# Combination of the first experts, layer norm and relational table as one stage over groups of node tiles

### Which function is being tuned?

```python
y_tok = ybuf[idx, pos_g] * (prb * kept)[:, None]
y = y_tok.reshape(B, L, D)
y = jnp.nan_to_num(y, nan=0.0, posinf=10000.0, neginf=-10000.0)
...
x = x + y[0]
xn = (x - mean(x)) / sqrt(var(x) + 1e-5)
xt = jnp.einsum('ni,rio->rno', xn, W0)      # 8 relations
msg = jax.nn.relu(xt[edge_type, src] + b0)  # gathered by edge, then summed by dst
```

### What does the change do?

The two stages become one, `combine_table_stage`, over six groups of 2, 3, 5, 5, 5 and 5 tiles. GpSimd issues all gathers with a semaphore for each tile; ScalarE does the weighing and the layer norm's scaling (VectorE before), and the high part of the transposed tile straight from PSUM (through ACC on ScalarE and GpSimd before). VectorE's work on a group (replacements, addition, statistics, in all 19 operations and one per tile) is cut into steps that are dealt out by length between the bias additions of the group before, in all its tiles but the last. The replacement takes five passes: three comparisons with a second operation, an addition, and one copy under a mask. TensorE transposes tile t+1 after the first of the four products of tile t. `combine_stage` keeps only the second use, with unchanged operations.

```diff
+    CUTS = (0, 2, 5, 10, 15, 20, NT)
...
+            sizes = [3 * m] * 3 + [5 * m] * 3 + [6] * m + [3] * 13
+            done = 0
+            while done < len(sizes) and sum(sizes[:done]) * 5 * (n - 1) < sum(sizes) * (5 * j + slot + 1):
+                done += 1
+            return done
...
+        @block.scalar
...
+            weigh(0)
+            weigh(1)
+            root(0)
+            normal(0)
+            act.wait_ge(s_ld, 48)
+            for k in range(KD):
+                nc.scalar.activation(w_hi[:, k], w[:, k], ACT.Copy).then_inc(s_whi, 1)
+            high(0)
+            for q in range(NG):
+                for t in range(CUTS[q], CUTS[q + 1]):
+                    for r in range(R2):
+                        act.wait_ge(s_bias, t * R2 + r + 1)
+                        nc.scalar.activation(rows[:, t % 2, r, :], rows[:, t % 2, r, :], ACT.Relu).then_inc(s_relu, 1)
+                        if q + 1 < NG and (t - CUTS[q], r) == rooted(q):
+                            root(q + 1)
+                        if r == 0 and t + 1 < NT:
+                            high(t + 1)
+                    if t == CUTS[q] and q + 2 < NG:
+                        weigh(q + 2)
+                    if q + 1 < NG and t == CUTS[q + 1] - 2:
+                        normal(q + 1)
...
+        @block.tensor
...
+            turn(0)
+            pe.wait_ge(s_wlo, KD)
             for t in range(NT):
...
+                pe.wait_ge(s_xl, t + 1)
                 for r in range(R2):
-
-                    pe.wait_ge(s_add, t * R2 + (r + 1))
+                    if t > 0:
+                        pe.wait_ge(s_bias, (t - 1) * R2 + r + 1)
                     for k in range(KD):
                         for x, m in ((x_lo, w_hi), (x_hi, w_lo), (x_hi, w_hi)):
...
                     ins.then_inc(s_mm, 1)
-
-            rounds(pe, products)
+                    if r == 0 and t + 1 < NT:
+                        turn(t + 1)
...
+                if k == 0:
+                    dve.wait_ge(s_wr, b)
+                    ins = dve.tensor_scalar(hole, r, 0.0, 0.0, ALU.mult, ALU.not_equal)
+                elif k == 1:
+                    ins = dve.tensor_scalar(high_in[:, 0:n], r, 3.4028234e38, 1.0e4, ALU.is_gt, ALU.mult)
+                elif k == 2:
+                    ins = dve.tensor_scalar(low_in[:, 0:n], r, -3.4028234e38, -1.0e4, ALU.is_lt, ALU.mult)
+                elif k == 3:
+                    ins = dve.tensor_tensor(low_in[:, 0:n], low_in[:, 0:n], high_in[:, 0:n], ALU.add)
+                elif k == 4:
+                    ins = dve.copy_predicated(r, hole, low_in[:, 0:n, :])
+                elif k == 5:
+                    ins = dve.tensor_tensor(x, x, r, ALU.add)
...
+            for k in range(ops(0)):
+                chain(0, k)
             for k in range(KD):
                 dve.wait_ge(s_whi, k + 1)
                 dve.tensor_tensor(w_lo[:, k], w[:, k], w_hi[:, k], ALU.subtract).then_inc(s_wlo, 1)
...
+            dve.wait_ge(s_ld, 48)
+            lower(0)
+            for q in range(NG):
+                done = 0
+                for t in range(CUTS[q], CUTS[q + 1]):
+                    for slot in range(5):
+                        if slot == 2:
+                            if t + 1 < NT:
+                                lower(t + 1)
+                        else:
+                            r = slot if slot < 2 else slot - 1
+                            if r == 0 and t >= 2:
+                                dve.wait_ge(s_st[t % 2], 16 * (t // 2))
+                            dve.wait_ge(s_mm, t * R2 + r + 1)
+                            nc.vector.tensor_tensor(rows[:, t % 2, r, :], ps[r][:], b2[:].rearrange("p r d -> p (r d)"), ALU.add).then_inc(s_bias, 1)
+                        while done < due(q, t - CUTS[q], slot):
+                            chain(q + 1, done)
+                            done += 1
```

More of the change, by code:

```diff
@@ L2178, in _, with combine_stage @@
             rounds(dve, results)
-def combine_stage(nc, g, which):
-    pre = f"cb{which}_"
+def combine_stage(nc, g):
+    pre = "cb_"
     GT = 5
@@ L2187, in combine_stage @@
     with ExitStack() as ctx:
-        sb = lambda n, s, d=F32: ctx.enter_context(nc.sbuf_tensor(pre + n, s, d))
-        bad = sb("bad", [P, GT, D], I32)
-        low = sb("low", [P, 3, D])
         s_g = [g.sem(f"{pre}gather{k}") for k in range(NG)]
@@ L2194, in combine_stage @@
         rows = (g.Z, g.Y)
-        filled = g.YB[0:NE * B0 if which == 0 else NB1 * B1, :]
+        filled = g.YB[0:NB1 * B1, :]
         @block.gpsimd
@@ L2199, in _ @@
             for t in range(NT):
-                for k in range(which + 1):
+                for k in range(2):
                     pool.indirect_dma_start(rows[k][:, t, :], None, filled, bass.IndirectOffsetOnAxis(g.gslot[:, k, t:t + 1], axis=0)).then_inc(s_g[t // GT], 16)
@@ L2205, in _ @@
             step = Steps(dve, s_dve)
-            if which == 0:
-                for j, v in enumerate((0.0, 1.0e4, -1.0e4)):
-                    step(dve.memset(low[:, j, :], v))
             for q in range(NG):
-                dve.wait_ge(s_g[q], 16 * GT * (which + 1))
+                dve.wait_ge(s_g[q], 16 * GT * 2)
                 sl = slice(q * GT, (q + 1) * GT)
                 x = g.X[:, sl, :]
-                for k in range(which + 1):
+                for k in range(2):
                     r = rows[k][:, sl, :]
                     step(dve.tensor_tensor(r, r, bcast(g.wgt[:, k, sl], 2, D), ALU.mult))
[L2216 to L2223, removed]
                     step(dve.tensor_tensor(x, x, r, ALU.add))
@@ L2228, in _, with combine_table_stage @@
         def _(sp):
[L2229 to L2244, removed]
+            for q in range(NG):
+                sp.wait_ge(s_x, q + 1)
+                full = GT if q < NG - 1 else GT - 1
+                sp.dma_start(g.out[q * GT * P:(q * GT + full) * P, :].rearrange("(t p) d -> p t d", p=P), g.X[:, q * GT:q * GT + full, :]).then_inc(s_out, 16)
+            sp.dma_start(g.out[(NT - 1) * P:N, :], g.X[0:LAST, NT - 1, :]).then_inc(s_out, 16)
+            sp.wait_ge(s_out, 16 * (NG + 1))
+def combine_table_stage(nc, g):
+    CUTS = (0, 2, 5, 10, 15, 20, NT)
+    NG = len(CUTS) - 1
     R2 = NREL // 2
     with ExitStack() as ctx:
-        sb = lambda n, s, d=F32: ctx.enter_context(nc.sbuf_tensor(pre + n, s, d))
+        sb = lambda n, s, d=F32: ctx.enter_context(nc.sbuf_tensor("ct_" + n, s, d))
         w = sb("w", [P, KD, NREL, D]); w_hi = sb("w_hi", [P, KD, NREL, D], F32R); w_lo = sb("w_lo", [P, KD, NREL, D], F32R)
@@ L2250, in rgcn_table_stage @@
         rows = sb("rows", [P, 2, R2, 2 * D])
[L2251 to L2255, removed]
@@ L2256, in rgcn_table_stage @@
-        s_turn = g.sem(pre + "turn"); s_whi = g.sem(pre + "w_hi"); s_wlo = g.sem(pre + "w_lo"); s_xl = g.sem(pre + "x_lo")
-        s_st = [g.sem(f"{pre}st{k}") for k in range(2)]
-        block = ctx.enter_context(nc.Block())
[L2260 to L2265, removed]
+        bad = sb("bad", [P, 5, D], I32)
+        high_in = sb("high_in", [P, 5, D]); low_in = sb("low_in", [P, 5, D])
@@ new lines, in combine_table_stage @@
+        off = sb("off", [P, NT])
+        ps_t = [ctx.enter_context(nc.psum_tensor(f"ct_t{k}", [P, 512], F32)) for k in range(2)]
+        ps = [ctx.enter_context(nc.psum_tensor(f"ct_p{k}", [P, 512], F32)) for k in range(R2)]
+        s_ld = g.sem("ct_load"); s_whi = g.sem("ct_w_hi"); s_wlo = g.sem("ct_w_lo")
+        s_g = [g.sem(f"ct_gather{t}") for t in range(NT)]
+        s_wr = g.sem("ct_weighed"); s_ch = g.sem("ct_chain"); s_var = g.sem("ct_var"); s_sq = g.sem("ct_sqrt"); s_nr = g.sem("ct_scales")
@@ new lines, in combine_table_stage, with ops, due @@
+        s_ln = g.sem("ct_ln"); s_tr = g.sem("ct_turned"); s_xh = g.sem("ct_x_hi"); s_xl = g.sem("ct_x_lo")
+        s_mm = g.sem("ct_products"); s_bias = g.sem("ct_bias"); s_relu = g.sem("ct_relu")
+        s_st = [g.sem(f"ct_stored{k}") for k in range(2)]
+        block = ctx.enter_context(nc.Block())
+        def ops(q):
+            return 19 + CUTS[q + 1] - CUTS[q]
+        def due(q, j, slot):
+            if q + 1 == NG:
+                return 0
+            n, m = CUTS[q + 1] - CUTS[q], CUTS[q + 2] - CUTS[q + 1]
+            sizes = [3 * m] * 3 + [5 * m] * 3 + [6] * m + [3] * 13
[3 more added lines that the diff above has]
+            return done
@@ new lines, in rooted, with _ @@
+        def rooted(q):
+            n = CUTS[q + 1] - CUTS[q]
+            var = 6 + CUTS[q + 2] - CUTS[q + 1] + 7
+            return next((j, (0, 1, 1, 2, 3)[slot]) for j in range(n) for slot in range(5) if due(q, j, slot) >= var)
+        @block.sync
+        def _(sp):
+            for k in range(KD):
+                sp.dma_start(w[:, k], g.rW0[:, k * P:(k + 1) * P, :].rearrange("r p o -> p r o")).then_inc(s_ld, 16)
+            sp.dma_start(b2[:], bcast(g.rb0, 0, 2).partition_broadcast(P)).then_inc(s_ld, 16)
```

(114 more changed lines are left out.)

### Where does the old version spend its time?

How to read it: one execution, slowest core, us unless ns; L and a number is a source line. 1 busy time by engine, 2 the same in 40 slices (tenths; PEclk the granted TensorE clock), 3 DMA queues, 4 the chain that set the end, 5 groups by cost and what they waited for, 6 DMA issues and landing times. The chain is left out here.

```text
span 3016.6 us, 36862 instructions
## 1 busy us (share of the span) xinstructions
PE 1716.8 (57%) x9758; PEld 1186.2 (39%) x9758; DVE 1518.4 (50%) x4439; ACT 925.0 (31%) x2310; POOL 1401.2 (46%) x1479
## 2 busy tenths in 40 slices
PE   3466666662389709935765664344444307898970
PEld 2233333321378607813433332111111107888860
DVE  4466666658156485523333332232333406787863
ACT  1233333332155304421211112010111006776750
POOL 0577777720300130067777774777777260000016
PEclk9655555555589859957787876555555558999995
DMA  3344444422153113544455547433333125454544
GB/s 107 100 110 111 111 110 111 110 78 68 49 184 126 51 59 131 191 146 146 147 161 159 157 150 261 144 105 106 106 105 105 45 87 206 171 201 162 198 135 122
DMA packets 249611, 386.93 MB, mean 128 GB/s; under 512 B 48364, under 2 KB 191394, under 8 KB 249113
## 3 DMA queue, kind: packets, MB, share of 16 engines
q0 software_dynamic: 70704, 196.84, 22.4%
q1 hardware_dynamic: 178680, 187.49, 18.7%
HBM read 285.37 MB, written 99.46 MB: 128 GB/s over the span
## 5 line engine op out<-in xcount | busy, mean ns | idle before, releaser
L712 POOL DMA_INDIRECT ga_ring<-h_table,srcI x416 | 406.5, 977 | 221.8 <-issue 221.8
L1330 POOL DMA_INDIRECT le_ring<-rel_table,relI x416 | 393.5, 946 | 156.4 <-issue 156.4
L1081 POOL DMA_INDIRECT ep_ring<-rel_table,relI x416 | 398.1, 957 | 144.8 <-issue 141.5
L1238 DVE TENSOR_TENSOR ACC<-ACC,ep_B 128x64 f32 x416 | 92.3, 222 | 343.8 <-PE ep_B L1185 290.0
L1548 DVE TENSOR_TENSOR ACC<-ACC,le_B 128x64 f32 x416 | 92.3, 222 | 333.9 <-PE le_B L1444 282.5
L1430 PE MATMUL le_A<-le_ring,le_hot 128*32 128x256 f32 x832 | 112.3, 633 | 231.9 <-DMA le_ring<-rel_table,relI 192.4
L2041 PE MATMUL ex_py<-ex_w_lo,ex_h_hi 128*128 128x256 f32 x720 | 213.3, 296 | 15.9 <-DVE ex_h_lo L2160 15.0
L1175 PE MATMUL ep_A<-ep_ring,ep_hot 128*32 128x256 f32 x832 | 88.6, 507 | 219.1 <-DMA ep_ring<-rel_table,relI 195.0
L2041 PE MATMUL ex_ph<-ex_x_lo,ex_w_hi 128*128 128x256 f32 (+1 forms) x592 | 189.7, 320 | 34.9 <-ACT ex_h_hi L2106 14.8
L2105 ACT ACTIVATE ex_hT<-ex_ph,ex_b1c 128x256 f32<-128x256 f32 (+1 forms) x296 | 154.4, 521 | 170.3 <-PE ex_ph L2043 169.6
L2042 PE MATMUL ex_py<-ex_w_hi,ex_h_lo 128*128 128x256 f32 x720 | 204.3, 284 | 0.0
(11 more groups left out here) (379 smaller groups left out, 4475.9 us busy)
## 6 DMA issues: line engine op xcount, KB each, us to landing
Y<-in_L_ffn_W SPq DMA_DIRECT2D x30, 1024.0 KB
Z<-in_L_ffn_W SPq DMA_DIRECT2D x30, 1024.0 KB
rel_table<-rg_rows SPq DMA_DIRECT2D x25, 1024.0 KB
rel_table<-Z SPq DMA_DIRECT2D x25, 1024.0 KB
slots_in<-zrow SPq DMA_DIRECT2D x6, 2048.0 KB, 10.7
Y<-in_L_ffn_w SPq DMA_DIRECT2D x8, 1024.0 KB
Z<-in_L_ffn_w SPq DMA_DIRECT2D x8, 1024.0 KB
ga_ring<-h_table,srcI POOLq DMA_INDIRECT x416
```

Source lines behind the costliest of these rows:

```text
L712: pool.indirect_dma_start(ring[:, k, :], None, g.Htab, bass.IndirectOffsetOnAxis(g.srcI[:, tile:tile + 1], axis=0)).then_inc(s_g[k // CK], 16)
L1081: pool.indirect_dma_start(ring[:, k, :], None, table, bass.IndirectOffsetOnAxis(g.relI[:, tile:tile + 1], axis=0)).then_inc(s_g[k // 4], 16)
L1238: dve.tensor_tensor(acc, acc, b[:, :, j * WIN:(j + 1) * WIN], ALU.add).then_inc(s_acc, 1)
L1330: pool.indirect_dma_start(ring[:, k, :], None, table, bass.IndirectOffsetOnAxis(g.relI[:, tile:tile + 1], axis=0)).then_inc(s_g[k // 4], 16)
```

### How long did it take before?

| | us |
|---|---|
| median of 3 runs | 3018.44 (3014.19 to 3020.1) |
| the profiled execution: its own time | 3018.6 |
| the profiled execution: span of its trace | 3016.6 |
| last PSUM add of the first experts (VectorE) starts | 1034.49 |
| last addition to X in the combination starts | 1105.09 |
| issue of the relation weights' load | 1107.43 |
| 25 bn_stats of the layer norm, start and length | 1123.43, 8.26 |
| ScalarE's load of the table for the square root | 1120.73, 1.28 |
| 25 scalings of the layer norm, start and length | 1135.18, 8.16 |
| last bias addition of the table starts | 1284.67 |
| first gather of the edge pass is issued | 1292.74 |

### What was predicted before the run?

The prediction took TensorE to idle through two stages ahead of the loop over tiles, then alone to set its pace. First product 84 us earlier, less 25 us for a longer loop, saves 59 us: 2960 us, range 2945 to 2982.

### Did it help?

Change in run time: -1.6%.

The kernel now takes 2969.19 us (median of 4 runs, 2967.97 to 2970.72), against 3018.16 us before (4 runs, 3014.19 to 3020.1). The ratio is 0.984 with a 95% interval of 0.9823 to 0.9857: 49 us less. The traced execution has a span of 2969.0 us, 47.6 us less than before.

A forecast was written before the change was run, and what follows sets the result against it.

The forecast's parts named there:

- first term: Ahead of the loop: with VectorE's work for groups 2 to 6 moved, first product at about 1063 us, 84 us earlier.
- The landing: Start of the merged stage: two gathers landed at about 1046.5 us, by 1.7 us from issue's end to first weighing.
- The second term: Loop over tiles: transposes, short groups and later imbalance lengthen it from 138 to 163 us, 25 us given back.
- The transposes: TensorE in the loop: two transposes a tile, about 0.4 us, cost 10 us in all.
- The imbalance in the groups of five: Later part of the loop, after the short groups: imbalance costs some 4 us.
- about TensorE's pace: Groups of five in the loop: they run at about TensorE's pace, 5.5 us a tile plus about 0.4 for transposes.
- VectorE needs 6.5 us a tile in four of five tiles: Groups of five: VectorE's work dealt over four tiles is 6.5 us each; fifth tile free, PSUM tiles absorb the lag.
- the 11 us for the short groups of two and three tiles: Loop's start: a chain of 8 us on one tile and one of 12 us on two cost about 11 us more.
- The strongest way to the other side: Whole loop: VectorE's interruptions keep TensorE at 1.2 GHz, loop 268 us, kernel near 3064 us; chance of slower 0.04.

### Why was the prediction right, and where its terms were off?

The forecast was 2960 us, within 2945 to 2982; the time is 2969.2 us, 49 us saved where 59 were forecast.

The main cause of the gain is overlap. Before, VectorE's additions, replacements and layer norm of 25 tiles ran ahead of the first product, and the products then ran with TensorE alone setting the pace. The change does all but the first two tiles' share under the products. With that work put back ahead of the first product and all else of the change kept, the kernel took 3012.05 us, 43 us more than the changed one. In that run the work of the groups behind the first filled 60 us without a product.

The forecast's first term, that the first product starts 84 us earlier, at 1063 us, measured 79 us (1067.63 us). It assumed that the first two gathers land by 1046.5 us; the weighing began at 1049.77 us, and these 3.3 us are most of the miss. The other 1.3 us lie between the layer norm and the first product, 7.9 us where 6.5 were left: VectorE's 4.49 us of weight split start 3.0 us late, behind ScalarE's scaling and its half of the high part. The landing was taken from the kernel before, where it follows 1.9 us behind a gather's issue (read as 1.7 us) with the DMA engines busy for 0.29 of the time (1042.5 to 1050.5 us); in the new stage a 2 MB load of weights runs beside the gathers, and they are busy for 0.94 of the same 8 us. With the load held back until the second gather had landed, the first weighing followed 1.9 us behind the gather's issue instead of 5.8 us. The Trainium skill, DMA: Bandwidth & Descriptors, section Issuing engines are not separate DMA queues, says that transfers started by different engines run on the same 16 DMA engines and interleave; this case's trace agrees, with 5.8 against 1.9 us. Holding the load back gained little in all (2970.87 us in one run), since the gathers of tiles 3 and 4 then met the load and ScalarE's program weighs them ahead of the first square root.

The second term, 25 us for a longer loop over tiles (from the first product to the last bias addition), measured 28.7 us, from three parts, of which one was much too small. The transposes were put at 10 us and cost 6: in the last five tiles, which have no other addition, a tile with transposes takes 5.69 us against 5.44, and 24 tiles have them. The imbalance in the groups of five was put at 4 us and is 4: fifteen tiles take 89.5 us against 81.6, less 3.8 us of transposes. These are mostly three waits of about 1 us for the next group's first normalised rows. That these groups run at about TensorE's pace held. Its reason, that VectorE needs 6.5 us a tile in four of five tiles and the PSUM tiles absorb the lag, was too pessimistic: in those four tiles VectorE was busy for 21.2 to 21.4 of 23.3 us, 5.3 us a tile, which is less than TensorE's 5.8. The term that failed in size is the 11 us for the short groups of two and three tiles, whose successors' work has only one and two tiles to hide in: five tiles took 48.9 instead of 29.1 us, 19.8 us more, 18.5 without the transposes. With five equal groups the loop took 149.5 instead of 166.6 us and the kernel 2963.41 us, although its first product came 10 us later. So the short first groups did win 10 us at the start, and paid 17 us for it.

The estimate of 11 us named only VectorE's work, 8 us on one tile and 12 us on two. In the trace 17 of the 18.5 us are 12.3 us of waits and about 5 us of slow clock. The transposes of tile 2 (tiles are counted from 0) stand in TensorE's program behind the first product of tile 1, and their rows depend on the end of VectorE's whole work on the next group; TensorE waited 5.89 us there with three products ready behind, and 3.23 us at tile 5, and for the low part of a tile 0.78 and 2.39 us. The clock fell to 1.2 GHz within the first of these waits and again 1 us after the one of 2.39 us. At 1.2 GHz ran ten matmuls behind the first, and two ahead of and thirteen behind the one of 3.23 us, at 0.43 instead of 0.23 us from start to start: 2 and 3 us. With the two transposes moved behind the fourth product the kernel took 2965.21 us and the loop 162.3 us, 4.3 us less, and the waits fell from 12.3 to 8.5 us. The Trainium skill, PSUM — Partial Sum Buffer, section Engine vs sequencer instructions, states that TensorE's matmuls start and complete in program order; the trace agrees, with those 5.89 us. What remains of the 18.5 us goes with VectorE's work over one tile and over two: VectorE never stood idle for more than 0.6 us from the first bias addition to the end of the second group's layer norm.

The strongest way to the other side was that VectorE's interruptions keep TensorE at 1.2 GHz through the whole loop. This did not come true: TensorE ran 15 of the fifth tile's 24 matmuls still at 1.2 GHz, and stayed at the full clock from the sixth on (granted 1.00 in the middle fifteen). VectorE's longest step takes 1.71 us, and the four PSUM tiles bridge it: behind that step three bias additions run in a row (from 1128.65 us), with TensorE busy throughout.

The shorter replacement of NaN and infinities is not the main cause: in the kernel before, alone, it gave 13 us (3006.05 us). In the new stage most of it runs while TensorE is busy, and what it gives there was not measured; all of the change but the overlap gave 7 us together (3012.05 against 3019.32 us).

The loop ended 50.5 us earlier and the span is 47.6 us shorter. Of the 2.9 us between, 1.9 lie at the entry of the last combination, whose first gather follows 8.8 instead of 6.9 us of idle time. What causes this was not tried.

### What carries over to other kernels?

If one engine works through a stage alone and another then sets the pace with slack on the first, deal the first's work between the second's steps: here, dealt by length, TensorE's 5.7 us a tile became 5.96 us while VectorE did 12 us more a group (no other way of dealing was tried). Choose the group sizes by the cost of both ends: a smaller first group starts the loop sooner (10 us here), but its successor's work is squeezed into few tiles (17 us here). An operation that prepares the next group belongs in an engine's program behind the work that is ready (4 us here), and a landing time read from a quiet stage doesn't hold when a load is put beside it.

### What did the runs show of the hardware that was not expected?

- An indirect gather of 128 rows of 1 KB was used 1.9 us after its issue with quiet DMA engines and 5.8 us after it beside a 2 MB load.
- After a wait of 5.89 us TensorE worked at 1.2 GHz for 4.3 us (1083.40 to 1087.7 us) and then at 2.4 GHz. After a wait of 2.39 us TensorE resumed at 2.4 GHz, fell to 1.2 GHz 1 us later (at 1104.93 us a matmul took 0.62 instead of 0.39 us) and stayed there over a wait of 3.23 us and 5.6 us of work behind it (1109.21 to 1114.8 us). Waits of about 1 us in the later groups left the clock at 1.00.
- ScalarE scaled five tiles of 128 x 256 values, with a bias and a scale for each partition, in 2.57 us, 0.51 us each; VectorE had done 25 in 8.16 us, 0.33 us each. ScalarE had time to spare there (52.7 of 89.4 us busy); no run put the scaling back on VectorE.
